# Tile sums seeded into PSUM banks, and 8 tiles in three of four images

### What is the reference?

```python
g = v.reshape(B, 32, 4, 56, 56)                                # group norm
n = ((g - mean(g)) / sqrt(var(g) + 1e-5)).reshape(v.shape)
fact = gamma * rsqrt(var + EPS); ws = w * fact                 # batch norm folded in
delta = max(abs(ws), axis=(1, 2, 3)) / 127
wq = clip(round(ws / delta), -128, 127) * delta
y = conv3x3(n, wq, padding=1) + round(bias / delta) * delta
out = x + where(y >= 0, y, 0.125 * y)
```

### What was edited?

Images 1 to 3 get 8 tiles (32 rows) in place of 7, so their direct parts shrink from 14 to 12 rows each and their form matmuls grow from 392 to 448 columns. Image 0 keeps 7. The forms are regrouped (1 with 3, 2 with 4, 0 with 5). The products are combined partly by TensorE: ScalarE writes -2 times bank 1 into bank 2 and bank 3 into bank 4, and forms 2 and 4 accumulate there; VectorE writes the four line sums into banks 3, 5, 0 and 2, and forms 5 and 0 accumulate on two of them. Direct pieces stand between the pairs of form products. `mix`, `even_odd`, `rows_01`, `rows_23` and `add_ends` (seven VectorE instructions for one image) become `sums`, `evens_of`, `lines_23` and `lines_01` (four); ScalarE gets `seed_2`, `seed_4` and `copy_odds` in place of the two copies of form 3, and the leaky ReLU of the outer lines is done line by line. The rest word of edges 2, 3, 4 and 7 is made by GpSimd as a plain subtraction, the steps of image 2 go from GpSimd to VectorE, and a third of the first edge's centring and head words goes from VectorE to ScalarE. Of the 34 small warming matmuls ahead of the first piece 24 stay, and two of 512 columns join them.

```diff
-TILES = 7
+TILES = (7, 8, 8, 8)
 FORMS = 6
-
-SLOT = {1: 0, 2: 1, 3: 2, 4: 3, 0: 4, 5: 5}
-GROUP_FORMS = ((1, 2), (3, 4), (0, 5))
+GROUP_FORMS = ((1, 3), (2, 4), (0, 5))
...
+        def rest_of(eng, e):
+            eng.wait_ge(xn_ok, e)
+            eng.wait_ge(head_ok, e)
+            return eng.tensor_tensor(edge_words(rest, e), by_row(normal(e)), edge_words(head, e), ALU.subtract)
...
             group_scale(0)
             group_scale(1)
+            pool_rest(2)
+            pool_rest(3)
+            group_scale(2)
+            pool_rest(4)
             pool_steps(3)
-            pool_steps(2)
-            group_scale(2)
             group_scale(3)
+            pool_rest(7)
...
             def copy_form1(i):
                 act.wait_ge(form_done[0], 2 * i + 1)
                 if i:
-                    act.wait_ge(mixed_ok, 2 * i)
-                act.activation(form1[:, :], bank_of(1), ACT.Identity, bias=ybias[:, :], scale=k6).then_inc(form1_ok, 1)
-
-            def copy_form3(i, n):
-                act.wait_ge(form_done[1], 2 * i + 1)
+                    act.wait_ge(sum_ok, i)
+                act.activation(form1[:, 0:COLS[i]], bank_of(i, 1), ACT.Copy, scale=-4.0).then_inc(form1_ok, 1)
+
+            def seed_2(i):
+                act.wait_ge(form_done[0], 2 * i + 1)
                 if i:
-                    act.wait_ge(evens_ok, 2 * i)
-                act.activation(form3[:, n, :], bank_of(3), ACT.Copy, scale=(k24, k12)[n]).then_inc(form3_ok, 1)
+                    act.wait_ge(mid_out, i)
+                else:
+                    act.wait_ge(wF_ok, 3)
+                act.activation(bank_of(i, 2), bank_of(i, 1), ACT.Copy, scale=-2.0).then_inc(seed2_ok, 1)
+
+            def seed_4(i):
+                act.wait_ge(form_done[0], 2 * i + 2)
+                if i:
+                    act.wait_ge(odds_ok, i)
+                act.activation(bank_of(i, 4), bank_of(i, 3), ACT.Copy).then_inc(seed4_ok, 1)
+
+            def copy_odds(i):
+                act.wait_ge(form_done[1], 2 * i + 2)
+                if i:
+                    act.wait_ge(lines_ok, 2 * i)
+                act.activation(evens[:, 1, 0:COLS[i]], bank_of(i, 4), ACT.Copy).then_inc(odds_ok, 1)
 
             def bend_mid(i):
-                act.wait_ge(four_ok, 2 * (i + 1))
-                act.activation(mid_psum().rearrange("p (t f w) -> p f t w", f=2, w=W),
-                               four[:, 1:3, :].rearrange("p f (t w) -> p f t w", w=W), ACT.Prelu,
+                act.wait_ge(lines_ok, 2 * (i + 1))
+                act.activation(banks_of(i, 2, 1), banks_of(i, 2, 1), ACT.Prelu, bias=ybias[:, :], scale=k12,
                                alpha=SLOPE).then_inc(bent_mid, 1)
 
-            def bend_ends(i):
-                act.wait_ge(ends_ok, i + 1)
-                act.activation(acc[:, 4:6, 0:CF], acc[:, 4:6, 0:CF], ACT.Prelu, alpha=SLOPE).then_inc(bent_ends, 1)
+            def bend_line(i, line):
+
+                bank = 0 if line == 0 else 5
+                act.wait_ge(form_done[2], 2 * i + (2 if line == 0 else 1))
+                act.activation(bank_of(i, bank), bank_of(i, bank), ACT.Prelu, bias=ybias[:, :], scale=k12,
+                               alpha=SLOPE).then_inc(bent_ends, 1)
...
-            def mix(i, n):
+            def sums(i):
                 dve.wait_ge(form1_ok, i + 1)
-                dve.wait_ge(form_done[0], 2 * (i + 1))
-                dve.scalar_tensor_tensor(bank_of((1, 2)[n]), bank_of(2), (k6, nk6)[n], form1[:, :], ALU.mult,
-                                         ALU.add).then_inc(mixed_ok, 1)
-
-            def even_odd(i, n):
-                dve.wait_ge(form3_ok, 2 * i + n + 1)
-                dve.wait_ge(form_done[1], 2 * (i + 1))
-                dve.scalar_tensor_tensor(evens[:, n, :], bank_of(4), (k24, nk12)[n], form3[:, n, :], ALU.mult,
+                dve.wait_ge(seed2_ok, i + 1)
+                dve.wait_ge(form_done[1], 2 * i + 1)
+                dve.tensor_tensor(bank_of(i, 1), form1[:, 0:COLS[i]], bank_of(i, 2), ALU.subtract).then_inc(sum_ok, 1)
+
+            def evens_of(i):
+                dve.wait_ge(odds_ok, i + 1)
+                if i:
+                    dve.wait_ge(lines_ok, 2 * i)
+                dve.scalar_tensor_tensor(evens[:, 0, 0:COLS[i]], evens[:, 1, 0:COLS[i]], -0.5, bank_of(i, 3), ALU.mult,
                                          ALU.add).then_inc(evens_ok, 1)
 
-            def rows_01(i):
-                dve.wait_ge(mixed_ok, 2 * (i + 1))
-                dve.wait_ge(evens_ok, 2 * (i + 1))
+            def lines_23(i):
+                dve.wait_ge(sum_ok, i + 1)
+                dve.wait_ge(evens_ok, i + 1)
                 if i:
-                    dve.wait_ge(bent_mid, i)
-                dve.tensor_tensor(four[:, 0:2, :], evens[:, :, :], acc[:, 0:2, 0:CF], ALU.add).then_inc(four_ok, 1)
-
-            def rows_23(i):
-                dve.wait_ge(mixed_ok, 2 * (i + 1))
-                dve.wait_ge(evens_ok, 2 * (i + 1))
+                    dve.wait_ge(ends_out, 2 * i - 1)
+                dve.scalar_tensor_tensor(banks_of(i, 3, 2), evens[:, :, 0:COLS[i]], 4.0, banks_of(i, 1, 1), ALU.mult,
+                                         ALU.add).then_inc(lines_ok, 1)
+
+            def lines_01(i):
+                dve.wait_ge(lines_ok, 2 * i + 1)
                 if i:
-                    dve.wait_ge(bent_mid, i)
-                dve.scalar_tensor_tensor(four[:, 2:4, :], evens[:, :, :], 4.0, acc[:, 0:2, 0:CF], ALU.mult,
-                                         ALU.add).then_inc(four_ok, 1)
-
-            def add_ends(i):
-                dve.wait_ge(form_done[2], 2 * (i + 1))
-                dve.wait_ge(four_ok, 2 * (i + 1))
-                dve.scalar_tensor_tensor(acc[:, 4:6, 0:CF], acc[:, 4:6, 0:CF], k12, four[:, 0:4:3, :], ALU.mult,
-                                         ALU.add).then_inc(ends_ok, 1)
+                    dve.wait_ge(ends_out, 2 * i)
+                dve.tensor_tensor(banks_of(i, 0, 2), evens[:, :, 0:COLS[i]], banks_of(i, 1, 1), ALU.add).then_inc(lines_ok, 1)
...
             image_piece(13)
-            mix(3, 1)
-            even_odd(3, 0)
-            even_odd(3, 1)
-            rows_23(3)
-            rows_01(3)
-            add_ends(3)
+            image_line(3, 3)
+            image_piece(14)
             image_mid(3)
-            image_ends(3)
-            image_piece(14)
+            image_line(3, 0)
             image_piece(15)
             image_piece(16)
...
+            warm(acc[:, 3, 0:P], 6)
+            pe.wait_ge(pivot_ok, 2)
+            fill(4)
+            pe.wait_ge(gstat_ok, 1)
+            fill(5)
+            warm(acc[:, 3, 0:P], 18)
...
+            def form(i, g, f):
+                number = GROUP_FORMS[g][f]
                 pe.wait_ge(fhead_ok[g], i + 1)
                 pe.wait_ge(frest_ok[g], i + 1)
-                for f, form in enumerate(GROUP_FORMS[g]):
-                    for dx in range(3):
-                        for n, part in enumerate((fhead, frest)):
-                            ins = pe.matmul(bank_rows(form), wF[:, form, dx, :], part[:, i % 2, g, f::2, dx:dx + W],
-                                            start=(dx == 0 and n == 0), stop=(dx == 2 and n == 1))
-                    ins.then_inc(form_done[g], 1)
-
-            def forms_12(i):
-                if i == 0:
+                for dx in range(3):
+                    for n, part in enumerate((fhead, frest)):
+                        ins = pe.matmul(bank_of(i, number).rearrange("p (t w) -> p t w", w=W), wF[:, number, dx, :],
+                                        part[:, i % 2, g, f:2 * TILES[i]:2, dx:dx + W],
+                                        start=(g == 0 and dx == 0 and n == 0), stop=(dx == 2 and n == 1),
+                                        skip_group_check=(g > 0))
+                ins.then_inc(form_done[g], 1)
...
+            def form2_onto(i):
+                pe.wait_ge(seed2_ok, i + 1)
+                form(i, 1, 0)
+
+            def form4_onto(i):
+                pe.wait_ge(seed4_ok, i + 1)
+                form(i, 1, 1)
+
+            def form5_onto(i):
                 if i == 0:
                     pe.wait_ge(wF05_ok, 2)
-                else:
-                    pe.wait_ge(ends_out, i)
-                filtered(i, 2)
+                pe.wait_ge(lines_ok, 2 * i + 1)
+                form(i, 2, 1)
+
+            def form0_onto(i):
+                pe.wait_ge(lines_ok, 2 * i + 2)
+                form(i, 2, 0)
...
             direct(1)
             mean_of(1)
             direct(2)
+            variance_of(1)
+            form1_of(0)
+            form3_of(0)
             direct(3)
-            variance_of(1)
-            forms_12(0)
-            forms_34(0)
-            forms_05(0)
+            form2_onto(0)
+            form4_onto(0)
             direct(4)
+            form5_onto(0)
+            form0_onto(0)
             mean_of(2)
             direct(5)
             direct(6)
```

(240 more changed lines are left out.)

286 lines of the change are left out of this document (135 added, 151 removed).

### Where does the old version spend its time?

One profiled execution on the slowest core, in us unless ns is written; L12 is line 12 of the kernel. 1 busy time (PEld: TensorE's weight loads), 2 busy tenths in 40 slices (PEclk: granted clock), 3 DMA queues, 4 the chain that ended last, 5 costly groups with the idle time before them and its releaser, 6 DMA issues.

```text
span 98.2 us, 2078 instructions; the slowest of 8 cores (96.8 to 98.2 us)
## 1 busy us (share of the span) xinstructions
PE 85.4 (87%) x596; PEld 55.0 (56%) x596; DVE 86.6 (88%) x181; ACT 72.9 (74%) x98; POOL 18.8 (19%) x22
## 2 busy tenths in 40 slices
PE   0029996979999999799999999999999999999960
PEld 0029975865656555355655556556555555555750
DVE  3877676999999959998999999999999999999921
ACT  2356690898798499999899999998996099433530
POOL 5313860100000800699530000002000000000000
PEclk9999999999999999999999999999999999999999
DMA  1979999989322000040300722004007300092084
GB/s 19 293 176 283 318 327 322 343 288 368 131 97 78 3 0 0 0 164 0 156 8 7 286 96 109 0 0 170 0 33 290 158 15 0 0 377 113 8 327 164
DMA packets 3466, 13.56 MB, mean 138 GB/s; under 512 B 384, under 2 KB 1024, under 8 KB 3072
## 3 DMA queue, kind: packets, MB, share of 16 engines
q1 hardware_dynamic: 3456, 13.44, 39.9%
HBM read 7.01 MB, written 6.42 MB: 137 GB/s over the span
## 4 chain that ended last, share of the span: by engine, by line
PE 59%; DMA 10%; DVE 8%; ACT 7%; issue 7%; POOL 3%; SPq 3%; DVEq 0%; ACTq 0%; POOLq 0%
PE rows L964 39%; PE acc L999 19%; DMA xt<-in_x 10%; POOL scale L347 3%; ACT unused L385 2%; SPq L291 2%; ACT head L424 1%; DVE head L668 1%; DVE acc L779 1%; DVE four L766 1%; ACT form L445 1%; DVE xt L795 1%; ACT acc L455 1%; SPq L287 1%; DVE rest L674 1%
## 5 line engine op out<-in xcount | busy, mean ns | idle before, releaser
L964 PE MATMUL rows<-head,wT 128*128 128x392 f16 (+2 forms) x144 | 44.9, 320 | 0.9 <-DVE rest L674 0.6
L964 PE MATMUL rows<-rest,wT 128*128 128x392 f16 (+2 forms) x144 | 44.8, 320 | 0.0
L999 PE MATMUL acc<-fhead,wF 128*128 128x392 f16 x72 | 24.0, 333 | 0.0
L999 PE MATMUL acc<-frest,wF 128*128 128x392 f16 x72 | 24.0, 333 | 0.0
L964 PEld LDWEIGHTS rows<-head,wT 128*128 128x128 f16 x144 | 14.4, 100 | 10.0 <-issue 1.4
L964 PEld LDWEIGHTS rows<-rest,wT 128*128 128x128 f16 x144 | 14.0, 97 | 8.5
L432 ACT ACTIVATE fhead<-forms,scale 128x784 f16<-128x784 f32 x12 | 11.3, 947 | 3.3 <-DVE forms L720 3.3
L459 ACT ACTIVATE rows<-rows,ybias,scales 128x392 f32<-128x392 f32 (+2 forms) x17 | 10.6, 623 | 2.4 <-PE rows L964 2.4
L746 DVE SCALAR_TENSOR_TENSOR frest<-forms,scale,fhead 128x784 f16<-128x784 f32 x12 | 12.1, 1035 | 0.0
L281 POOL TENSOR_TENSOR steps<-xt 128x1568 f32<-128x1568 f32 (+2 forms) x4 | 10.8, 2711 | 6.1 <-DVE forms L733 5.8
L795 DVE TENSOR_TENSOR xt<-rows,xt 128x392 f32<-128x392 f32 (+2 forms) x17 | 9.2, 538 | 2.3 <-ACT rows L459 2.3
(11 more groups left out here) (109 smaller groups left out, 116.6 us busy)
## 6 DMA issues: line engine op xcount, KB each, us to landing
xt<-in_x SPq DMA_DIRECT2D x3, 1568.0 KB, 18.8
out<-xt SPq DMA_DIRECT2D x4, 784.0 KB, 3.6
out<-xt SPq DMA_DIRECT2D x7, 392.0 KB, 2.6
xt<-in_x SPq DMA_DIRECT2D x3, 392.0 KB, 7.6
xt<-in_x SPq DMA_DIRECT2D x2, 196.0 KB, 7.8
packed<-in_weights SPq DMA_DIRECT2D x1, 290.0 KB, 3.3
packed<-in_weights SPq DMA_DIRECT2D x1, 288.0 KB, 3.9
out<-xt SPq DMA_DIRECT2D x1, 196.0 KB, 3.9
```

Of the source, the lines that this page charges most:

```text
L964: ins = pe.matmul(to, wT[:, tap, :], part[:, e % 2, r0 + dy:r1 + dy, dx:dx + W], start=(tap == 0 and part is head), stop=(tap == TAPS - 1 ...
L999: ins = pe.matmul(bank_rows(form), wF[:, form, dx, :], part[:, i % 2, g, f::2, dx:dx + W], start=(dx == 0 and n == 0), stop=(dx == 2 and n ...
```

### How long did it take before?

| what | before |
|---|---|
| time, median of 3 | 99.57 us |
| profiled execution, its own time | 99.91 us |
| its span (core 4, the slowest) | 98.2 us |
| TensorE (PE) busy | 85.4 us (87%) |
| VectorE (DVE) busy | 86.6 us (88%) |
| ScalarE (ACT) busy | 72.9 us (74%) |
| GpSimd (POOL) busy | 18.8 us (19%) |
| granted TensorE clock, slowest core | 1.000 |
| share of the chain that ended last | PE 59%, DMA 10%, DVE 8%, ACT 7% |

### What was expected?

TensorE was taken to bound the kernel from about 22 us to the last piece. The terms -2.6 - 0.9 + 1.2 + 0.5 gave -1.8 us, so 97.8 us, 8 times in 10 between 96.5 and 99.3 us.

### What happened to the run time?

New time over old: 1.0168, so slower.

The changed kernel takes 101.28 us (median of 4 runs, 101.06 to 101.47) against 99.56 us, a ratio of 1.0168 (95% interval 1.0147 to 1.019): 1.7 us slower. The profiled execution took 101.47 us, 1.56 us more than the one before, of which 1.2 us lie in the span of the slowest core (98.2 to 99.4 us) and about 0.3 us outside it.

The account below looks back on a forecast made before the run.

Parts of the forecast that it names:

- TensorE bounds the middle, and 6,048 columns are 2.6 us: From about 22 us to the last piece: 2,016 matmul columns saved in each of three images, 2.6 us, all on the path.
- The 0.9 us wait ahead of the second mean goes: Middle of the kernel: TensorE's one larger wait, 0.9 us for a ScalarE copy ahead of the second mean, should go.
- New idle time of 1.2 us, direct pieces cover most of it: Forms 2 and 4 wait for seeds, 5 and 0 for line sums; direct pieces mostly cover this, leaving 1.2 us idle.
- the chain would just fill piece 14: Last image: its copy, evens and line sum were said to just fill direct piece 14.
- The stall that it named, at piece 4 for GpSimd's rest word: Direct piece 4 now needs a rest word from the slower GpSimd; counted among the new waits, without its own size.
- VectorE has room and so keeps TensorE fed: VectorE loses combining instructions and rest words, gains image 2's steps; near 77 us busy it can keep TensorE fed.
- Half a microsecond more tail: Kernel end: the middle rows' store starts later against the last matmul and is larger, adding 0.5 us of tail.
- The way to the other side, stalls of about 1 us an image and a late store, 100.2 us: Seeds alternating with products stall TensorE about 1 us an image, late store adds more: 100.2 us; chance of slower 0.11.

### Why was the prediction wrong?

The forecast was 97.8 us, faster by 1.8 us; the kernel takes 101.28 us, slower by 1.7 us. The main cause of the measured slowdown is the tail, the time from VectorE's last addition to the end: the store of image 3's middle rows is released so late that it is still under way, with the last small ones, when all computing is done. Without that store the changed kernel is 1.4 us faster (ratio to the kernel before 1.0029 in place of 1.0168), while the kernel before gains nothing without it (0.9993). And the gain that should have stood against this was lost to new waits of TensorE, in full: from its first direct matmul to its last TensorE takes 76.8 us after and 76.7 us before, on every core. Of the 3.5 us between forecast and measurement these waits are 3.0 us: 4.2 us where 1.2 us were put down.

Step by step:

- **TensorE bounds the middle, and 6,048 columns are 2.6 us: right.** At the measured pace, 0.42 ns a column, they are 2.5 us. But in the changed kernel columns alone no longer set the time: with 7 tiles put back in all images 2.0 us of waits vanished as the columns returned, and the kernel was only 0.4% slower than the changed one, within the intervals.
- **The 0.9 us wait ahead of the second mean goes: right.** It is gone, and so is a wait of 0.4 us ahead of the last piece.
- **New idle time of 1.2 us, direct pieces cover most of it: this step failed.** Counted by the starts of the matmuls (how much later each one starts than the pace of its columns asks) it is 4.2 us: 0.70 us ahead of form 5 in each of images 1 to 3; 0.73 us in image 0, where the weights for forms 0 and 5 are made behind the line sum; 0.4 us ahead of form 0; 0.7 us around the variance of image 1, whose matmul was moved ahead of a direct piece, of which 0.2 us is a wait for ScalarE's squares and for the rest the trace shows nothing that it waits for; and 0.25 us more up to direct piece 2, whose bank waits for VectorE. The greater part, 2.8 us, is the waits ahead of form 5, and there the cover was looked at and not summed. Copy 0.55, even sum 0.63, double line sum 1.11 us and the pauses between them make 3.3 us from form 4 to form 5, and the one direct piece makes 2.6 us. The eighth tile worsens both ends of this comparison, since it shortens the piece and lengthens the sums. The prediction did say that the chain would just fill piece 14; the three instructions are 2.3 us and would have fitted, and the pauses of 0.1 to 0.4 us at each hand-over, which it left out, were the difference. The stall that it named, at piece 4 for GpSimd's rest word, did not come.
- **VectorE has room and so keeps TensorE fed: the first half right, the second not.** It is busy for 79.4 us in place of 86.6 us (77 forecast), and TensorE waits for it all the same. The chain needs it at one moment, not on average.
- **Half a microsecond more tail: the mechanism was right, the size was off.** It is 1.2 us in the mean of the cores, 2.1 to 3.4 us from the last addition to the end of the span. The store was released 3.1 us ahead of the last addition's end before, and 1.4 us after. With 7 tiles and the store of 784 KB again, released 2.0 us ahead, the tail was still 2.9 us, and with line 3 made first, 896 KB released 2.1 us ahead, it was 2.9 us as well: lateness weighs more than size.
- **Not in the sum at all: 0.3 us outside the span.** Nine more semaphores in the kernel before did nothing (0.9991), so this cause stays open.
- **The way to the other side, stalls of about 1 us an image and a late store, 100.2 us:** this is what came, with a chance of 0.11 put on slower, and the time was still 1.1 us more than it said. The stalls stood at the line sums, not at the seeds, which the direct pieces covered.

The prediction's sum with the measured terms is -2.5 - 1.1 for the second mean (counted by starts) - 0.5 for the smaller old waits + 4.2 = 0.1 us up to the last matmul, then + 1.2 for the tail and + 0.3 outside: 1.6 us, against 1.7 us measured.

That the waits are a matter of order was tried by moving work. With the sum for form 5 made first, its wait vanished and stood again ahead of form 0, and the last matmul came no earlier from the first direct piece on. With two direct pieces as cover in images 0 to 2, and the addition of piece 11 ahead of the line sums, the waits ahead of forms 5 and 0 in these images were gone, with VectorE and ScalarE as busy as before the move. TensorE then took 75.7 us from its first direct matmul to its last in place of 76.8 us; the time was 100.67 us, a ratio of 1.0107. So the amount of work on VectorE and ScalarE does not force these waits. It was not free of ScalarE, though: of some 2.4 us of waits that went, about 1.2 us stood again, nearly all around the variances of images 2 and 3. And the tail grew from 3.4 to 3.8 us, so the transfers at the end took another part of what the matmuls gained.

### What carries over to other kernels?

When a product is made to accumulate on sums that other engines write, write down the whole chain from the product ahead of it to the last bank that it fills, with 0.1 to 0.4 us for each hand-over, and compare it with the work that stands between; taking out one link moves the wait to the next consumer. Then look at what is released last: an order that brings a large store nearer to the end can cost what the matmuls save, here 1.4 us. A shrunken covering piece and a grown chain are the two sides of one change of tile count, and both belong in the sum.

### What did the runs show of the hardware?

- With two direct pieces between forms 4 and 5, TensorE paused for 2.1 us on every core. This was followed by a lower clock on three cores of eight and by none on the others.
- The hand-over from a VectorE write in PSUM to the matmul that accumulates on it showed 0.35 to 0.44 us between the end of the sum and the start of the matmul, at least twice the 0.17 us between the end of ScalarE's copy and the start of VectorE's even sum.
